# Half of an output projection taken into the attention, and a LayerNorm done in pairs of tiles

## What was changed

The half of the projection that needs only `aT[:, 0]` runs in two steps inside the attention, behind steps 21 and 23 (unit 2, key blocks 5 and 7): two tiles each into one PSUM bank that the quantisation also uses, and one VectorE add of 128x512 puts them into `own`. The tail projects the second half alone, one matmul per tile. The LayerNorm ahead of the MLP takes its root, reciprocal and application per pair of tiles, and the list of steps interleaves the pairs. The closing LayerNorm uses the same pair functions and keeps its order.

```diff
+        def ln_pair_root(act, g, pair):
+            tiles = slice(2 * pair, 2 * pair + 2)
+            act.wait_ge("ln_aggr", GRP * g + 2 * (pair + 1))
+            ln_free(act, g)
+            act.e.activation(std[:, g % 2, tiles], mv[:, g % 2, tiles, 1], ACT.Sqrt, bias=ln_eps[:, :], scale=1.0).then_inc(signals["ln_std"], 1)
+
+        def ln_pair_apply(dve, g, pair):
+            tiles = slice(2 * pair, 2 * pair + 2)
+            dve.wait_ge("ln_std", ln_pairs(g, pair))
+            dve.e.reciprocal(rstd[:, g % 2, tiles], std[:, g % 2, tiles]).then_inc(signals["ln_rstd"], 1)
+            dve.wait_ge("ln_rstd", ln_pairs(g, pair))
+            for i in range(2 * pair, 2 * pair + 2):
+                dve.e.tensor_scalar(own[:, i, :], own[:, i, :], mv[:, g % 2, i, 0:1], rstd[:, g % 2, i:i + 1],
+                                    ALU.subtract, ALU.mult).then_inc(signals["ln_x"], 1)
...
         def relu_steps():
-            steps = [("tail", i) for i in range(NO)] + [("tail_add", pair) for pair in range(NO // 2)] + [("ln_before",), ("turn", 0), ("turn", 2)]
+            steps = [("tail", i) for i in range(NO)] + [("tail_add", 0), ("tail_stats", 0), ("tail_add", 1), ("ln_before", 0), ("turn", 0),
+                                                        ("tail_stats", 1), ("ln_before", 1), ("turn", 2)]
...
-                    project_out(pe, i, bank[i])
+                    project_out(pe, i, 1, bank[i][:, 0:D]).then_inc(signals["ao_sum"], 1)
...
-                    ln_root_act(act, LN_FIRST[2])
+                    ln_pair_root(act, LN_FIRST[2], *a)
...
+                    dve.wait_ge("ao_half_in", pair + 1)
                     for i in tiles:
                         dve.wait_ge("ao_sum", i + 1)
-                        dve.wait_ge("ao_xb", i + 1)
                         e.tensor_tensor(own[:, i, :], bank[i][:, 0:D], own[:, i, :], ALU.add).then_inc(signals["ao_added"], 1)
-                    ln_pair_stats(dve, LN_FIRST[2], own, tiles, "ao_added", 0)
+                elif kind == "tail_stats":
+                    pair, = a
+                    ln_pair_stats(dve, LN_FIRST[2], own, range(2 * pair, 2 * pair + 2), "ao_added", 0)
...
-                    ln_apply(dve, LN_FIRST[2], own[:, :, :])
+                    ln_pair_apply(dve, LN_FIRST[2], *a)
...
+        OUT_HALF = 2 * NT + 5, 2 * NT + 7
...
                 if n >= 2:
                     steps.append(("weigh", n - 2))
+                if n in OUT_HALF:
+                    steps.append(("out_half", OUT_HALF.index(n)))
...
-        def project_out(pe, i, out):
-            pe.wait_ge("ao_aT", KB)
-            for k in range(KB):
-                m = pe.e.matmul(out[:, 0:D], A.aT[:, k, i * P:(i + 1) * P], A.w_o[:, k, :], start=k == 0, stop=k == KB - 1, skip_group_check=True)
-            m.then_inc(signals["ao_sum"], 1)
+        def project_out(pe, i, half, out):
+            pe.wait_ge("ao_aT", half + 1)
+            return pe.e.matmul(out, A.aT[:, half, i * P:(i + 1) * P], A.w_o[:, half, :], start=True, stop=True, skip_group_check=True)
...
+                elif kind == "out_half":        # TensorE
+                    pair, = a
+                    out = attn_take(pe, kind, pair)
+                    for i in range(2):
+                        m = project_out(pe, 2 * pair + i, 0, out[:, i * D:(i + 1) * D])
+                    m.then_inc(signals["ao_half"], 1)
...
+                elif kind == "out_half":        # VectorE
+                    pair, = a
+                    tiles = own[:, 2 * pair:2 * pair + 2, :].rearrange("p i d -> p (i d)")
+                    dve.wait_ge("ao_half", pair + 1)
+                    dve.wait_ge("ao_xb", NO)
+                    e.tensor_tensor(tiles, attn_bank(kind, pair), tiles, ALU.add).then_inc(signals["ao_half_in"], 1)
```

More of the change, by code:

```diff
@@ L123 @@
     "a_sum": "scores of two heads", "a_exp": "their exponentials", "w_sum": "values weighed, two heads of a block of keys", "w_turn": "a unit's outputs turned", "a_recip": "one by the sums of the exponentials",
-    "a_out": "outputs of a unit", "ao_aT": "two units' outputs turned back", "ao_sum": "output projection of a tile", "ao_added": "own tile plus it",
+    "a_out": "outputs of a unit", "ao_aT": "two units' outputs turned back", "ao_half": "output projection of two tiles, first half of the heads", "ao_half_in": "tiles plus it", "ao_sum": "output projection of a tile, second half", "ao_added": "own tile plus it",
     "gen_sum": "scores of a tile of queries", "gen_max": "their maxima", "gen_neg": "negated", "gen_turn": "turned", "gen_part": "first part, rest and second part", "gen_lo": "third part",
@@ L1337, in program, with ln_pairs @@
         SQ_BANK, POOL_SQUARES = 3, MB - 2
+        def ln_pairs(g, pair):
+            return g + 1 + pair + (g == LN_FIRST[3])
+        def ln_pair_root(act, g, pair):
[11 more added lines that the diff above has]
+                                    ALU.subtract, ALU.mult).then_inc(signals["ln_x"], 1)
         def relu_steps():
-            steps = [("tail", i) for i in range(NO)] + [("tail_add", pair) for pair in range(NO // 2)] + [("ln_before",), ("turn", 0), ("turn", 2)]
+            steps = [("tail", i) for i in range(NO)] + [("tail_add", 0), ("tail_stats", 0), ("tail_add", 1), ("ln_before", 0), ("turn", 0),
+                                                        ("tail_stats", 1), ("ln_before", 1), ("turn", 2)]
             for m in range(MB + 1):
@@ L1441, in relu_act @@
                 elif kind == "finish":
[L1442 to L1447, removed]
+                    ln_pair_root(act, LN_FIRST[3], *a)
         def relu_dve(dve):
@@ L1492, in relu_dve @@
                 elif kind == "finish":
[L1493 to L1501, removed]
+                    ln_pair_apply(dve, LN_FIRST[3], *a)
         def relu_pool(pool):
@@ L1786, in attend_banks @@
                     free = 6 + (group + 1) % 2
-                if step[0] in ("quant_row", "quant_spread") or step[0] == "quant" and step[2].startswith("scale"):
+                if step[0] in ("quant_row", "quant_spread", "out_half") or step[0] == "quant" and step[2].startswith("scale"):
                     taken[step] = free, had.get(free), group
@@ L1805, in attn_take @@
                 pe.wait_ge(*(("tq_scale", 2 * (QUANTS[0] + had[1]) + int(had[2][-1]) + 1) if had[0] == "quant" else
-                             ("tq_peak", 4) if had[0] == "quant_row" else ("tq_z", 2)))
+                             ("tq_peak", 4) if had[0] == "quant_row" else ("ao_half_in", had[1] + 1) if had[0] == "out_half" else ("tq_z", 2)))
             pe.wait_ge("rq_lo", JOBS)
```

## What the kernel has to compute

```python
def _L1_attn_ref(x, Wq, bq, Wk, bk, Wv, bv, Wo, bo):
    ...                                   # 16 heads of 16, 512 queries of a core, 1024 keys
    attn = jax.nn.softmax(scores, axis=-1)
    out = jnp.einsum('bgqts,bgsd->bgqtd', attn, v)
    out = out.transpose(0, 3, 1, 2, 4).reshape(b, s, HID)
    return out @ Wo.T + bo
...
x = _layernorm(x + _L1_attn_ref(...), axis=-1)
x = _layernorm(x + _L1_ffn_ref(...), axis=-1)    # h = square(relu(x @ w1.T)), RMS norm, @ w2.T
```

## The kernel as it stood

| what | us |
|---|---|
| time, median of 3 runs (lowest to highest) | 311.42 (310.88 to 312.45) |
| the profiled execution's own time | 311.91 |
| its span on the slowest core (core 5) | 310.1 |
| spans of the other cores | 300.5 to 309.5 |
| busy in the span: TensorE, VectorE, ScalarE, GpSimd | 244.1, 206.0, 163.0, 89.5 |

### Profiler output for the unedited kernel

How to read it: one execution, slowest core, us unless ns; L and a number is a source line. 1 busy time by engine, 2 the same in 40 slices (tenths; PEclk the granted TensorE clock), 3 DMA queues, 4 the chain that set the end, 5 groups by cost and what they waited for, 6 DMA issues and landing times.

```text
span 310.1 us, 4327 instructions; the slowest of 8 cores (300.5 to 310.1 us)
## 1 busy us (share of the span) xinstructions
PE 244.1 (79%) x1584; PEld 127.2 (41%) x1584; DVE 206.0 (66%) x392; ACT 163.0 (53%) x267; POOL 89.5 (29%) x85
## 2 busy tenths in 40 slices
PE   0597999864986888599969989189799999658682
PEld 0244545542653544237648768111112222523461
DVE  1221697997898798989995877406537280459935
ACT  4726435541520158565453464189899999128410
POOL 4020422004000064635452365401450523004300
PEclk9999999998796899979989999759999999789967
DMA  6942261000000051000000329960101000000001
GB/s 114 297 145 67 48 193 68 3 0 2 0 2 0 2 164 53 0 2 0 3 0 1 135 75 164 165 110 0 68 2 69 2 0 1 0 2 0 1 0 68
DMA packets 10227, 15.71 MB, mean 51 GB/s; under 512 B 1110, under 2 KB 7254, under 8 KB 10198
## 3 DMA queue, kind: packets, MB, share of 16 engines
q1 hardware_dynamic: 10204, 15.42, 19.5%
HBM read 13.32 MB, written 2.10 MB: 50 GB/s over the span
## 4 chain that ended last, share of the span: by engine, by line
PE 40%; DVE 26%; issue 13%; ACT 11%; DMA 6%; SPq 2%; POOL 1%; DVEq 0%; ACTq 0%; POOLq 0%
PE psum L682 8%; ACT prob L1945 7%; PE psum L1117 4%; DVE scored L870 3%; PE psum L1924 3%; DMA w_qkvu<-in_w_qkvu 3%; PE psum L713 2%; PE psum L1606 2%; PE psum L1407 2%; PE psum L1616 2%; PE psum L732 2%; PE psum L1144 2%; PE psum L1888 2%; DVE hidden L1474 2%; DMA k_stack<-key_parts 2%
## 5 line engine op out<-in xcount | busy, mean ns | idle before, releaser
L1945 ACT ACTIVATE prob<-psum 128x1024 f32<-128x1024 f32 x64 | 59.1, 1204 | 6.7 <-PE psum L1914 6.7
L1924 PE MATMUL psum<-prob,v_all 128*32 128x512 f32 x256 | 35.4, 618 | 1.4 <-DVE tq_scale L543 1.4
L682 PE MATMUL psum<-xT,w_qkvu 128*128 128x512 f32 x48 | 24.3, 661 | 11.5 <-DMA w_qkvu<-in_w_qkvu 11.5
L1117 PE MATMUL psum<-xT,w_first 128*128 128x512 f16 x128 | 31.0, 395 | 2.3 <-ACT xT L1159 1.0
L1914 PE MATMUL psum<-q_stack,k_stack 64*128 64x512 f16 x128 | 23.7, 408 | 7.9 <-DMA q_stack<-query_parts 5.0
L1333 POOL TENSOR_TENSOR total<-total,square_h 128x512 f32<-128x512 f32 x14 | 20.3, 1449 | 19.6 <-ACT square_h L1180 19.2
L1914 PEld LDWEIGHTS psum<-q_stack,k_stack 64*128 64x128 f16 x128 | 5.7, 95 | 40.8 <-ACT prob L1945 33.6
L870 DVE TENSOR_TENSOR scored<-psum,decay 128x1024 f32<-128x1024 f32 x16 | 19.5, 1218 | 4.1 <-PE psum L713 3.7
L543 DVE TENSOR_SCALAR tq_scale<-psum 128x512 bf16<-128x512 f32 x8 | 5.5, 691 | 24.9 <-PE psum L529 24.9
L585 POOL TENSOR_TENSOR tq_diff<-tq_mag,tq_raw 128x1024 f32<-128x1024 bf16 x4 | 8.6, 2151 | 41.7 <-DVE tq_mag L569 41.7
L1117 PEld LDWEIGHTS psum<-xT,w_first 128*128 128x128 bf16 x128 | 12.5, 101 | 17.8 <-issue 3.3
(11 more groups left out here) (208 smaller groups left out, 507.9 us busy)
## 6 DMA issues: line engine op xcount, KB each, us to landing
tq_raw<-in_w_gu SPq DMA_DIRECT2D x4, 512.0 KB, 10.4
tq_raw<-in_w_proj SPq DMA_DIRECT2D x4, 512.0 KB, 3.4
k_stack<-key_parts SPq DMA_DIRECT2D x12, 128.0 KB, 4.2
xT<-in_xT SPq DMA_DIRECT2D x2, 512.0 KB, 8.0
w_qkvu<-in_w_qkvu SPq DMA_DIRECT2D x2, 512.0 KB, 9.6
x<-in_x SPq DMA_DIRECT2D x1, 1024.0 KB, 10.0
tq_raw<-in_w_fc SPq DMA_DIRECT2D x2, 512.0 KB, 3.7
key_parts<-parts SPq DMA_DIRECT2D x4, 256.0 KB, 3.2
```

The costliest lines, as they stand in the source:

```text
L682: m = e.matmul(out, L.w_qkvu[:, k, col:col + P], L.xT[:, s % 2, k, :], start=k == 0, stop=k == KB - 1, skip_group_check=True)
L1117: m = e.matmul(out, M.w_in[:, k, col:col + P], M.xT[:, g, part, k, :], start=first, stop=last, skip_group_check=True)
L1924: m = e.matmul(out_bank(n)[j * HP:(j + 1) * HP, :], v_all[:, kb, u * HU + j, :], A.prob[:, n % 3 * 2 + j // 2, j % 2 * N:(j % 2 + 1) * N], ...
L1945: e.activation(A.prob[:, buf, :], pairs[k % 3][:, :], ACT.Exp, scale=SCORE_SCALE).then_inc(signals["a_exp"], 1)
```

## Timing with the edit

Change in run time: +1.2%.

The changed kernel takes 315.44 us (median; 314.06 to 316.16) against 311.42 us. The ratio is 1.012 with a 95% interval of 1.008 to 1.016: slower by about 3.7 us.

The account below looks back on a forecast made before the run. The prediction took the unoverlapped chain from the projection to the high parts to bound the tail, with ScalarE busy 18.00 of 18 us around the inserts. Sum: 311.4 + 1.2 (tail) + 1.0 (inserts) = 313.6 us, range 311.6 to 315.2.

Parts of the forecast that it names:

- The chain from the projection to the MLP's input bounds the tail: Between attention and last MLP: nothing overlaps the 9.9 us from the projection to the high parts; all that follows waits.
- The halved projection lets the first pair start 1.2 us earlier: Tail's projection: eight of 16 matmul instructions go, so the first pair's statistics start at 269.35, not 270.57: 1.2 us gained.
- VectorE's order gives it all back, and the tail grows by 1.2 us: Tail: first turn's low part precedes the second pair's statistics, so the chain ends at 277.8 against 276.57, about 1.2 us longer.
- The inserts cost 1.0 us in all, as the score buffers hide half an exponential each: Attention's third group: two inserts of 1.0 to 1.3 us of TensorE each, partly hidden, lose 1.0 us (0 to 2).
- The strongest way to the other side, 310.1 us: Inserts hide wholly; the second pair's detour costs only 1.3 us, so the tail keeps the other half of its 2.6.

## Looking back

### Why the prediction was right, and which term was mis-sized

The main cause of the measured outcome is two costs that outweigh the halved projection. Putting the first half of the projection into the attention lengthens the stretch of exponentials by 1.7 to 2.0 us (60.92 us before, 62.64 and 62.90 in two profiles of the changed kernel). The order of steps in the LayerNorm adds 2.85 us to the chain behind the attention, from the projection to the first matmul of the MLP: VectorE's list has the first pair's low part, which needs that pair's transposes on TensorE and a copy on ScalarE, ahead of the second pair's statistics. A kernel with that order alone, and nothing moved into the attention, took 12.42 us for the chain against 9.57 before. The halved projection gives back 1.6 us: with the old order the chain was 7.99 us. Together the two stretches grew by 2.8 us in the first profile of the change and by 2.5 in the second, and the ratio, 1.012, stands for 3.7 us with an interval from 2.5 to 5.0. The stretches are means of cores and the time is that of the slowest, so the 1 us between them may be noise; what it is was not settled.

- *The chain from the projection to the MLP's input bounds the tail.* Right: nothing overlaps it, and the chain's changes went into the time. With the old order put back, and the inserts and the halved projection kept, the ratio fell from 1.012 to 1.002.
- *The halved projection lets the first pair start 1.2 us earlier.* Right in direction, and in size between what two comparisons give: as the mean of the cores the pair's statistics started 1.51 us after the projection's start against 3.01 before, 1.5 us earlier; between cores whose projection ran at a granted clock of 1.00 it was 1.48 against 2.34, 0.86 us earlier. The lines behind the forecast were those of a core that made its first tiles at a clock of 0.50, where the first sum took 2.25 us; at 1.00 it took 1.31. So the start itself was forecast too late, 2.67 us after the projection's start where 1.53 was measured on core 1.
- *VectorE's order gives it all back, and the tail grows by 1.2 us.* Right in its mechanism, and the step that carried the forecast: the chain grew by 1.06 us on the first die's cores, and by 0.53 in the second profile. With the second pair's statistics, root and normalisation moved ahead of the first pair's transposes, and nothing else changed, the chain fell to 8.08 us. That the size came near is partly luck, as two errors met inside the term: the start was 1.1 us earlier than counted, and the transposes cost 1.09 and 1.11 us a pair on core 1 where 0.7 and 0.8 were counted. On that core the granted clock fell within the projection (0.91 up to 267 us, 0.50 behind it, the lower level of 1.2 GHz). The second pair's transposes took 1.11 or 1.12 us on all eight cores, behind 3.59 us in which TensorE did nothing; the first pair's took 0.63 on three cores and 1.08 or 1.09 on five. The kernel before wasn't spared either: four of its cores took 1.91 to 1.94 us for the eight transposes and four 1.21 or 1.22. The Trainium skill, in "TensorE: Matmul & The Clock Gate", section "What's actually happening", says that the lower rate is TensorE's default and that activity releases it; the trace agrees: on core 3 of the changed kernel the clock rose from 0.50 (274 to 278 us) to 0.84 and 1.00 (278 to 282 us) while TensorE was busy throughout with the MLP's first matmuls.
- *The inserts cost 1.0 us in all, as the score buffers hide half an exponential each.* This is the term that was mis-sized: 1.7 to 2.0 us measured, and up to 2.2 in the other kernels with the same inserts. Without them the exponentials took 60.58 us. The length of an insert was right (1.07 us, 1.0 to 1.3 forecast). What was left out is their neighbours: quantisation matmuls took 0.31 us of TensorE (239.68 to 239.99) in the same step as the first insert, and each insert was followed by one that waited 0.25 us for the PSUM bank that both use. ScalarE idled four times, 1.54 us on one core. With the inserts six steps later, away from the quantisation, the exponentials grew by 0.8 us only, and the first insert left no gap on the core read. Which of the two neighbours' effects, TensorE's time or the bank, weighs more was not tried.
- *The strongest way to the other side, 310.1 us,* asked for inserts that hide wholly and a cheap second pair. Neither came. Even with the order mended and the inserts kept, the time was that of before (ratios of 1.002 with one root for four tiles, 1.004 with pairs), since the inserts cost what the projection saves.

The sum came to 313.6 us; the time by the ratio of the runs is 315.2 us, at the top of the range, and the median of 315.44 us lies 0.24 above it. What was 0.7 to 1.0 us too low in the sum is the inserts' term; the two measured terms would give 313.9 to 314.2 us. The rest has no term in the sum, and how much the last projection's clock adds stays open: the last stretch, from VectorE's last low part in the MLP to the end, took 13.01 us over all cores of the changed kernel's first profile, 11.50 on its first die and 13.54 in its second profile, against 12.05 before. In the kernel with late inserts the exponentials were 0.9 us shorter than in the changed one and the time was not, as its last stretch took 14.41 us. With late inserts and mended order together the stretch was 12.93 us and the ratio 1.001. Why that stretch runs at the lower clock on more cores in some kernels was not tried.

### What to carry to other kernels

Ahead of a split of a serial tail into pairs, write down the order in which each engine will meet the steps: an engine that must finish the first pair's last step before the second pair's first one serialises the pairs (2.9 us here), and moving the second pair's steps ahead in the list brought 2.6 us of it back, 2.1 to 2.3 between cores at a like clock. Work moved under a saturated engine is not free because it is short: inserts of 1.07 us each cost 1.9 us together beside the quantisation and 0.8 us away from it. So count what else the feeding engine has in the same steps and which buffers the newcomer shares, not its own length alone. And read the rows of a short burst on more than one core before pricing it: the first tile's sum took 2.25 us on one core and 1.31 on another.

### What the runs showed of the hardware

The granted clock of short bursts differs between cores that run the same program and decides their length: the 24 matmuls of the last projection's second half took 2.78 us on one core of the kernel before and 4.71 on another, and 4.46 on a core of the kernel with late inserts. Four transposes took 0.63 us or 1.1 us, and in one profile of the changed kernel the first pair on its first core needed 1.09 where another core needed 0.63. Two pairs at 1.1 us are 0.9 us more than at 0.63. That the halved projection brings the lower clock is not shown: in the second profile of the changed kernel the first pair took 0.63 or 0.64 us on all eight cores, and with the whole projection and the order of pairs the second pair took 1.04 to 1.12 as well. A halved projection is worth about 1.05 us of the chain where the projection runs at the higher clock (11.16 to 10.11 us, both with the order of pairs and transposes of 0.63 and 1.11), and 1.06 with the old order.
